# First-convolution stage of a two-block MetaFormer: weighing, adding and normalising handed to other engines

## The edit

- VectorE now weighs and adds in one instruction a tile: `X = YK * wk + X`, 14 instructions of 128 x 128 a group, where it ran two additions of 128 x 896.
- GpSimd no longer multiplies by the weights; the division by the norm stays with it.
- VectorE no longer writes `Hc`. It makes one small `shift` = -mean / deviation a group, and ScalarE writes `Hc` as `scale * X + shift`, 7 instructions a group. ScalarE does so two groups ahead of the group whose products it evacuates, and takes the square roots three groups ahead.
- ScalarE's and VectorE's loops over the groups are written out; they were hardware loops over five of the groups.

```diff
--- before.py
+++ after.py
@@ -648,20 +648,6 @@
             ins.then_inc(c_zero, 1)
 
 
-            def weigh(g, u, k_th):
-
-                first = isinstance(g, int) and g == 0
-                if first:
-                    po.wait_ge(s_y_first[1], 16)
-                else:
-                    po.wait_ge(s_y[u], 32 * (k_th - 1 + u))
-                po.sem_inc(tick, 1)
-                for k in range(1 if first else 0, 2):
-                    y = by_pixel(YK[u][k])
-                    ins = po.tensor_tensor(y, y, wk[k][:, ds(g * ROW, ROW)].unsqueeze(2).to_broadcast((P, ROW, C)), ALU.mult)
-                ins.then_inc(s_yw, 1)
-
-
             def over_norm(g, u, k_th):
                 po.wait_ge(c_h, g + 1)
                 po.wait_ge(c_n, g + 1)
@@ -670,15 +656,7 @@
                 po.tensor_tensor(by_pixel(A2[u]), by_pixel(Hc[u]), rnrm[u][:, :].unsqueeze(2).to_broadcast((P, ROW, C)),
                                  ALU.mult).then_inc(c_a2, 1)
 
-            def conv_step(g, u, k_th):
-                if there(g + 2):
-                    weigh(g + 2, u, k_th + 1)
-                over_norm(g, u, k_th)
-
-            po.wait_ge(R[0]["expd"], 2)
-            weigh(0, 0, 1)
-            weigh(1, 1, 1)
-            over_groups_ahead(po, conv_step)
+            over_groups_ahead(po, over_norm)
 
             send_tiles()
             send_back(1)
@@ -822,6 +800,14 @@
                 act.activation(sd[0][:, :], mv[0][:, :, 1], ACT.Sqrt, bias=eps_c[:, :])
                 act.activation(sd[1][:, :], mv[0][:, :, 1], ACT.Sqrt, scale=float(C)).then_inc(c_sd, 1)
 
+            def normalise(g):
+                u = g % 2
+                act.wait_ge(c_n, g + 1)
+
+                wait_from(act, c_tr, g - 1)
+                wait_from(act, c_a2, g - 1)
+                scale_shift(0, lambda n: pixel(X, g, n), lambda n: Hc[u][:, n * P:(n + 1) * P]).then_inc(c_h, 1)
+
             def out_of_turn(g):
                 act.wait_ge(c_tr, g + 1)
                 act.sem_inc(tick, 1)
@@ -843,18 +829,24 @@
                 ins.then_inc(c_y12, 1)
                 if there(g + 1):
                     out_of_turn(g + 1)
-                if there(g + 2):
-                    deviations(g + 2)
                 act.wait_ge(c_bd, g + 1)
                 act.sem_inc(tick, 1)
                 for h in range(2):
                     ins = act.activation(catB[:, ds(g * GW + h * half, half)], ps[6 + h][:, 0:half], ACT.Relu, scale=BN_SCALE)
                 ins.then_inc(c_cat, 1)
+                if there(g + 2):
+                    normalise(g + 2)
+                if there(g + 3):
+                    deviations(g + 3)
 
             deviations(0)
+            normalise(0)
             deviations(1)
             out_of_turn(0)
-            over_groups_ahead(act, conv_step)
+            normalise(1)
+            deviations(2)
+            for g in range(GROUPS):
+                conv_step(g, g % 2, g // 2 + 1)
 
 
             def out_of_taps(y, u):
@@ -1596,24 +1588,22 @@
 
             def add_results(g, u):
                 q = Chain(ve, c_f, 2 * g)
-                if isinstance(g, int) and g == 0:
-
-                    ve.wait_ge(R[0]["expd"], 2)
-                    ve.wait_ge(s_y_first[0], 16)
+                if g == 0:
+                    for k in range(2):
+                        ve.wait_ge(s_y_first[k], 16)
+                else:
+                    ve.wait_ge(s_y[u], 32 * ((g + u) // 2))
+                for k in range(2):
                     for n in range(ROW):
-                        ins = v.scalar_tensor_tensor(pixel(X, 0, n), YK[u][0][:, n * C:(n + 1) * C], wk[0][:, n:n + 1],
-                                                     pixel(X, 0, n), ALU.mult, ALU.add)
-                    q.order(ins)
-                    ve.wait_ge(s_yw, 1)
-                else:
-                    ve.wait_ge(s_yw, g + 1)
-                    q.order(v.tensor_tensor(group(X, g), group(X, g), YK[u][0], ALU.add))
-                v.tensor_tensor(group(X, g), group(X, g), YK[u][1], ALU.add).then_inc(c_add, 1)
+                        at = pixel(X, g, n)
+                        ins = v.scalar_tensor_tensor(at, YK[u][k][:, n * C:(n + 1) * C], wk[k][:, g * ROW + n:g * ROW + n + 1],
+                                                     at, ALU.mult, ALU.add)
+                    if k == 0:
+                        q.order(ins)
+                ins.then_inc(c_add, 1)
 
             def moments(g):
                 ve.wait_ge(c_add, g + 1)
-
-                wait_from(ve, c_h, g)
                 statistics(Chain(ve, c_f, 2 * g + 1), 0, g, c_var)
 
             def conv_step(g, u, k_th):
@@ -1621,25 +1611,22 @@
                     add_results(g + 1, 1 - u)
                 q = Chain(ve, c_vec, 3 * g)
                 ve.wait_ge(c_sd, g + 1)
+
+                wait_from(ve, c_h, g)
+                wait_from(ve, c_a2, g - 1)
                 q.order(v.reciprocal(rs[0][:, :], sd[0][:, :]))
-
-                wait_from(ve, c_tr, g - 1)
-                wait_from(ve, c_a2, g - 1)
-                ve.sem_inc(tick, 1)
-                for n in range(ROW):
-                    ins = v.tensor_scalar(Hc[u][:, n * P:(n + 1) * P], pixel(X, g, n), mv[0][:, n, 0:1], rs[0][:, n:n + 1],
-                                          ALU.subtract, ALU.mult)
-                ins.then_inc(c_h, 1)
-
+                shifted(0)
                 q.order(v.tensor_tensor(nrm[:, :], sd[1][:, :], rs[0][:, :], ALU.mult))
                 q.order(v.tensor_scalar(nrm[:, :], nrm[:, :], EPS_ATT, None, ALU.add))
                 v.reciprocal(rnrm[u][:, :], nrm[:, :]).then_inc(c_n, 1)
                 if there(g + 1):
                     moments(g + 1)
 
+            ve.wait_ge(R[0]["expd"], 2)
             add_results(0, 0)
             moments(0)
-            over_groups_ahead(ve, conv_step)
+            for g in range(GROUPS):
+                conv_step(g, g % 2, g // 2 + 1)
 
 
             def out_of_taps(y, u):
```

## The program it belongs to

```python
acc, _ = jax.lax.scan(body, acc0, (gate_up_proj, gate_up_proj_bias, down_proj, down_proj_bias, tok_w.T))  # acc + out * w_e
...
x = _from_tokens(t, x)                         # t = t + mixture(t): two results a token, each times its weight
x = x + _L1_conv_ref(_ln_c(x), ...)            # _ln_c: (v - mean) / sqrt(var + eps) over channels
...
x_0 = x                                        # inside _L1_conv_ref
x_1 = _cbr(_cbr(x, w1), wd1, dilation=1, padding=1)     # and x_2, x_3, x_4 in the same way
a2 = _attn(x_0.reshape(b, c, h * w))           # a = feat / (norm(feat) + EPS)
```

## Baseline

| | us |
|---|---|
| median of 3 runs (lowest, highest) | 795.42 (794.74, 798.25) |
| the profiled execution: own time; span of its trace | 795.96; 794.1 |
| PE, DVE, ACT, POOL busy | 609.9 (77%), 469.8 (59%), 439.4 (55%), 386.3 (49%) |

### One profiled run, no edit

The page is one execution under the profiler, slowest core; times in us unless marked ns, Lnnn a source line. Parts: engine busy times, 40 slices in busy tenths (PEclk is TensorE's granted clock), DMA queues, the critical chain, the costliest instruction groups (busy, mean ns, idle before and its releaser), DMA issues.

```text
span 794.1 us, 18584 instructions
## 1 busy us (share of the span) xinstructions
PE 609.9 (77%) x4431; PEld 520.6 (66%) x4432; DVE 469.8 (59%) x1677; ACT 439.4 (55%) x1590; POOL 386.3 (49%) x531
## 2 busy tenths in 40 slices
PE   2888861009999999906799997499999861999993
PEld 1567661009999999803344553399998851999993
DVE  4577855007777777859951346256777744455552
ACT  2566651008898998804462233459777620676762
POOL 4047777756788888866620000000333464466663
PEclk9855655559999999957899999589999875999998
DMA  5801112113333333265530012561233254333330
GB/s 216 259 29 55 55 52 83 53 49 83 91 98 87 91 91 88 64 196 175 191 94 0 24 47 74 139 216 63 76 124 127 78 200 140 105 107 103 100 93 9
DMA packets 71805, 79.94 MB, mean 101 GB/s; under 512 B 11844, under 2 KB 57800, under 8 KB 71492
## 3 DMA queue, kind: packets, MB, share of 16 engines
q1 hardware_dynamic: 61044, 55.95, 23.8%
q0 software_dynamic: 10704, 23.33, 8.5%
HBM read 43.36 MB, written 36.34 MB: 100 GB/s over the span
## 4 chain that ended last, share of the span: by engine, by line
PE 32%; DVE 8%; issue 5%; ACT 5%; DMA 3%; POOL 2%; SPq 1%; POOLq 0%; DVEq 0%; ACTq 0%
PE ps L1087 6%; PE ps L1103 5%; PE ps L1249 5%; ACT gram_dn L908 4%; PE ps L1174 2%; PE ps L1230 2%; PE ps L1276 2%; PE ps L1176 2%; PE ps L1208 1%; PE ps L1209 1%; POOL out L634 1%; DVE H L1630 1%; PE ps L1181 1%; DMA attention_xf<-HT_A 1%; DVE X L1610 1%
## 5 line engine op out<-in xcount | busy, mean ns | idle before, releaser
L1087 PE MATMUL ps<-xT,uT 128*128 128x128 f32 x1288 | 174.9, 280 | 0.4
L1087 PEld LDWEIGHTS ps<-xT,uT 128*128 128x128 f32 x1288 | 160.4, 196 | 2.8 <-issue 2.7
L630 POOL DMA_INDIRECT expert_results<-O,dest x105 | 106.0, 1009 | 33.4 <-issue 27.3
L1079 PE MATMUL ps<-ident,XB 128*128 128x128 f32 x161 | 45.2, 281 | 65.3 <-DMA XB<-expert_slots 65.3
L604 POOL DMA_INDIRECT expert_slots<-pads,pos x12 | 12.2, 1020 | 165.9 <-DVE pos L1444 154.8
L1549 DVE SCALAR_TENSOR_TENSOR hid<-ps,uT,gate 128x128 f32<-128x128 f32 x210 | 63.9, 346 | 48.5 <-ACT gate L777 47.6
L760 ACT ACTIVATE xT<-ps 128x128 f32<-128x128 f32 x161 | 45.5, 283 | 69.1 <-PE ps L1079 57.4
L908 ACT ACTIVATE gram_dn<-ps 128x128 f32<-128x128 f32 x256 | 66.3, 313 | 30.1 <-PE ps L1234 30.1
L783 ACT ACTIVATE hid<-ps,uT 128x128 f32<-128x128 f32 x224 | 63.8, 368 | 33.9 <-PE ps L1087 33.9
L593 POOL DMA_INDIRECT expert_slots<-travel,pos x56 | 54.1, 967 | 50.1 <-DVE pos L1444 33.3
L634 POOL DMA_INDIRECT out<-O,dest x56 | 55.8, 997 | 42.7 <-POOL dest L615 29.5
(11 more groups left out here) (276 smaller groups left out, 1313.0 us busy)
## 6 DMA issues: line engine op xcount, KB each, us to landing
XB<-expert_slots SPq DMA_DIRECT2D x56, 130.0 KB
XB<-expert_slots SPq DMA_DIRECT2D x105, 66.0 KB
travel<-expert_results SPq DMA_DIRECT2D x14, 448.0 KB, 4.5
tokens<-X SPq DMA_DIRECT2D x7, 448.0 KB, 5.4
travel<-attention_x SPq DMA_DIRECT2D x32, 98.0 KB
travel<-attention_xf SPq DMA_DIRECT2D x32, 98.0 KB
gu_y<-in_wtab SPq DMA_DIRECT2D x1, 3088.0 KB, 16.4
X<-in_x SPq DMA_DIRECT2D x1, 2688.0 KB, 8.9
```

Source lines behind the costliest of these rows:

```text
L630: po.indirect_dma_start(out=results, out_offset=bass.IndirectOffsetOnAxis(ap=dest[u][:, 0:1], axis=0), in_=O[u % OUT_SLOTS][:, :], in_offs ...
L1079: nc.tensor.transpose(ps[u % 2][:, 0:BLK], XB[u][:, 0:C], ident[:, :]).then_inc(s["T"], 1)
L1087: ins = mm(ps[2 + u % 4][:, c * BLK:(c + 1) * BLK], WB[u % W_SLOTS][:, c * P:(c + 1) * P], xT[u % 2][:, :], start=True, stop=True)
```

## Measured

The edit hardly moved the run time (-0.41%).

The changed kernel took 792.73 us, the median of 11 runs (790.62 to 796.63), where the kernel before took 796.9 us beside it (792.17 to 798.25). The ratio is 0.9959, with a 95% interval of 0.9939 to 0.9978: faster by 0.4%. The two medians lie 4.2 us apart, the means of the runs 3.3 us, which is what the ratio goes by. The profiled execution took 792.89 us, with a span of 791.1 us.

The account below looks back on a forecast made before the run. The prediction took ScalarE to bound the changed stage: four turns of 8.3 us and one of about 6.1 bring group 6 and the taps about 3.3 us earlier, giving 792.0 us, between 787.5 and 797.0.

Parts of the forecast that it names:

- VectorE bounds the stage before: In the stage of the kernel before, VectorE's additions, normalising and statistics follow one another and set the pace, 9.7 us a group.
- VectorE's new turn: In the changed stage VectorE needs some 7 to 8 us a group, about 3.7 us of it for fourteen weigh-and-adds.
- ScalarE takes over as the limit: In the changed stage ScalarE, with 2.8 us of normalising added a group, sets the pace at 8.3 us a turn.
- The rest of the sum: First ReLUs: group 1 near 373 us, four turns of 8.3 us, one about 6.1, group 6 about 3.3 us earlier.
- The way to slower: ScalarE's longer turn leaves TensorE waiting, clock near 0.50, turns of 11 us give 801 us; chance of slower 0.10.

## Looking back

### Why the prediction was right in its time and wrong in its limit

**The main cause.** VectorE was the limit of the stage before, with a turn of 9.6 us (the time from one group's additions to the next group's), and it still is, with 8.1 us. Per group its additions and normalising together took about 6.6 us before (one group: 2.40 + 2.45 + 1.89; the next: 1.06 + 2.46 + 2.86). These are lines of the kernel before:

```profile
363.79 2.45 DVE L1611 TENSOR_TENSOR X<-X,travel 128x896 f32 x1
...
366.64 1.89 DVE L1630 TENSOR_SCALAR gram_dn<-X,mv,rs 128x128 f32 x7 [0.28 <-DVE rs L1624]
...
371.09 1.06 DVE L1610 TENSOR_TENSOR X<-X,travel 128x896 f32 x1
372.18 2.46 DVE L1611 TENSOR_TENSOR X<-X,travel 128x896 f32 x1
...
374.93 2.86 DVE L1630 TENSOR_SCALAR H<-X,mv,rs 128x128 f32 x7 [0.19 <-DVE rs L1624]
```

In their place stand fourteen weigh-and-adds of 5.2 us. That is about 1.4 of the 1.5 us. From the first weigh-and-add to the first dilated taps, which TensorE starts when the stage is done, it went from 76.1 to 71.4 us, and the kernel from 796.9 to 792.73 us, a ratio of 0.9959 (0.9939 to 0.9978).

**The time.** 792.0 us was forecast, 792.73 us measured. The forecast gain was 3.3 us, and the measured 0.41% of 796 us is 3.3 us.

**VectorE bounds the stage before.** This step was right: with ScalarE left as it was and only the weighing fused on VectorE, the kernel took 792.69 us, as fast as the whole change.

**VectorE's new turn.** 7 to 8 us was forecast, with 3.7 us for the fourteen weigh-and-adds, and 8.1 us came. The weigh-and-adds take 3.9 us undisturbed, near the forecast, but 5.2 us in five of the seven groups. GpSimd's division by the norm ran inside them: it starts when ScalarE has normalised, and while it ran, for 1.7 to 2.3 us, one weigh-and-add took up to 1783 ns against a median of 346 ns. With the division left out none was longer than 352 ns, and the kernel took 789.24 us.

The Trainium skill states, on its page "SBUF — State Buffer" in the section "SBUF: two separate sides", that VectorE and GpSimd share a pair of ports as an exclusive lock for a whole instruction, when VectorE's instruction has two inputs in SBUF and GpSimd's reads SBUF. By that rule one weigh-and-add is blocked for about as long as one division, and the trace agrees: in each of these five groups exactly one was, and took 1.65 to 1.78 us beside a division of 1.68 to 2.26 us.

**ScalarE takes over as the limit.** This step failed: VectorE stayed the limit. ScalarE was put at 8.3 us a turn. The cost of its normalising was right, 2.80 us a group, but it waited 0.75 to 0.89 us for VectorE in the turns of the third to the sixth group. With three of the seven tiles taken from its normalising the turn did not move from 8.1 us; with the division left out ScalarE ran without waiting, at 7.1 us. So its own turn is 7.1 us: 2.8 us of work were added to the old turn of 6.4 us, and only 0.9 us of the waits in it were taken as covered, where 6.4 + 2.8 - 7.1 = 2.1 us were. The limit that was forecast at 8.3 us and the one that held, at 8.1 us, lie close by chance, so the time came out.

**The rest of the sum.** The forecast counted by the first ReLU of each group (groups from 0 to 6), where ScalarE starts to evacuate that group's products. Group 1's was said to stay in its place. Counted from the first weigh-and-add it came at 30.4 us instead of 28.6, 1.8 us later: ScalarE reaches it only behind the normalising of group 2, for which it waits for VectorE. From group 1 to group 6 it went from 42.8 us to 36.3 us, a gain of 6.5 us where 39.3 us and a gain of 3.5 were forecast; three turns took 8.0 to 8.1 us, and the last two, in which VectorE has no more weigh-and-adds to do, 6.8 and 5.3 us. The two errors offset each other in part, and 4.7 us are left to the first taps. About 1 us is lost ahead: from the start of GpSimd's last write of expert results to the first weigh-and-add it took 6.95 us instead of 5.90. VectorE now waits there for both loads of the first group. With GpSimd's weighing kept and only the normalising moved, so that it waited for one load, it took 5.7 us. In the kernel before only GpSimd waited for the second load, and it began to multiply 7.1 us after that write, so the wait for the second load accounts for the 1 us. What is left of the gain is 3.7 us, by the traces.

One thing stays open. The first block, whose code the change leaves as it was, ended about 2 us later in the traces of all four kernels in which VectorE weighs (the whole change, the same without the division or with four tiles normalised, and the weighing fused alone), but not where the normalising alone is moved. Whether these 2 us belong to the change or to the single executions is not shown. Behind the first taps, where the code is the same, the traced executions differ by up to 3.8 us, so one trace shows what happened in the stage, but the gain of the kernel only the repeated runs.

**Why the two halves do not add.** With the normalising moved alone the kernel took 792.16 us (0.9953), with the weighing fused alone 792.69 us (0.9948), with both 792.73 us. Moving the normalising to ScalarE also moves the start of GpSimd's division, from VectorE's last small step to the end of ScalarE's work. With the weighing fused alone the division ran beside the statistics, which took their 1.45 us all the same; with both it fell on the weigh-and-adds and took 1.3 us a group back. That is why the whole change is no faster than either half: with the division left out it took 789.24 us. To move only the start of the division was not tried. The intervals overlap, so no order among the three is claimed.

**The way to slower.** The forecast saw a way to a slower kernel, in which TensorE's clock stays near the 0.50 granted in the first group. It did not come. The granted clock was 0.50 from 355 to 366 us here too, but from 366 to 398 us it was 0.97, where the kernel before had 0.87, and TensorE was busy for 26.1 us of these 32 instead of 23.9.

### What to carry to other kernels

When work moves between engines, cost the new turn of every engine, the giver's too, and see which waits for which in the new order; a forecast limit that lies within 0.2 us of the one that holds can give the right time for the wrong reason. What a GpSimd instruction with inputs in SBUF costs depends on what VectorE does at that moment, so a change that shifts its start can give a gain back. In this kernel the place that cost nothing was beside VectorE's statistics. One input alone does not make a VectorE instruction safe: a step of 7 columns with one input was held up too.

### What the runs showed of the hardware

- A VectorE instruction of 7 columns can be held up about as long as one of 128. With the normalising moved alone, adding a constant to 7 columns took 1.54 us beside GpSimd's weighing, and 0.17 us without it. The statistics beside the same weighing took their usual 1.45 us.
- It works both ways: in that kernel GpSimd's division took 2.54 us beside VectorE's additions, where it took 1.68 us beside the statistics, with the weighing fused alone.
- Normalising a group of seven tiles, in one instruction a tile, took 1.88 us on VectorE when undisturbed, and 2.80 us on ScalarE. The slower engine paid here, where VectorE was the limit of the stage.
